# Another step order in the fourth layer's attention, and six PSUM banks in turn in the drains of the third and fourth layer

**Profile.** How to read it: one execution, slowest core, us unless ns; L and a number is a source line. 1 busy time by engine, 2 the same in 40 slices (tenths; PEclk the granted TensorE clock), 3 DMA queues, 4 the chain that set the end, 5 groups by cost and what they waited for, 6 DMA issues and landing times. The chain is left out here.

```text
span 1164.0 us, 22912 instructions
## 1 busy us (share of the span) xinstructions
PE 855.8 (74%) x7336; PEld 657.0 (56%) x7336; DVE 727.9 (63%) x1638; ACT 625.5 (54%) x1933; POOL 551.9 (47%) x596
## 2 busy tenths in 40 slices
PE   4778876995899999984005653689999899999417
PEld 2555555773566666663003443478777777777313
DVE  6999983774577777774941000467676676665675
ACT  4899984773687777781002221365555655555100
POOL 4888881556122222221015886465656656654101
PEclk9999997996899999997557776799999999999557
DMA  8600000000000000003102334400000000000202
GB/s 273 170 0 0 0 2 1 1 1 1 1 1 2 0 0 0 0 2 90 55 10 62 53 55 64 108 1 1 2 1 0 0 0 0 1 1 1 73 1 77
DMA packets 44355, 32.32 MB, mean 28 GB/s; under 512 B 2950, under 2 KB 41126, under 8 KB 44294
## 3 DMA queue, kind: packets, MB, share of 16 engines
q1 hardware_dynamic: 38407, 27.10, 8.0%
q0 software_dynamic: 5888, 4.46, 2.8%
HBM read 18.56 MB, written 12.86 MB: 27 GB/s over the span
## 5 line engine op out<-in xcount | busy, mean ns | idle before, releaser
L994 ACT ACTIVATE arena<-ps,arena 128x256 f32<-128x256 f32 x256 | 117.9, 473 | 34.2 <-DVE arena L1490 20.2
L1991 PEld LDWEIGHTS ps<-arena 128*128 128x128 f32 x1024 | 120.7, 192 | 14.7 <-issue 9.9
L1991 PE MATMUL ps<-arena 128*128 128x128 f32 x1024 | 127.9, 278 | 0.3 <-POOL arena L684 0.3
L1964 PE MATMUL ps<-arena,wdn 128*128 128x256 f32 x512 | 123.0, 384 | 3.7 <-POOL wdn L665 3.0
L916 ACT ACTIVATE arena<-ps,arena 128x256 f32<-128x256 f32 x256 | 118.3, 486 | 4.0 <-DVE arena L1274 3.5
L573 POOL TENSOR_TENSOR rrs<-rve,work 128x1 f32<-128x1 f32 x64 | 35.2, 550 | 147.4 <-DVE rve L1234 147.4
L1964 PEld LDWEIGHTS ps<-arena,wdn 128*128 128x128 f32 x512 | 94.6, 193 | 15.4 <-POOL wdn L665 3.5
L1274 DVE TENSOR_REDUCE arena<-ps 128x4 f32<-128x1024 f32 x64 | 78.1, 1222 | 17.5 <-PE ps L1828 17.1
L1490 DVE TENSOR_REDUCE arena<-ps 128x4 f32<-128x1024 f32 x64 | 77.6, 1212 | 14.3 <-PE ps L1964 14.1
L985 ACT ACTIVATE wdn<-ps 128x512 f32<-128x512 f32 x64 | 38.2, 597 | 85.4 <-PE ps L1991 85.4
L684 POOL TENSOR_TENSOR arena<-wpost,arena 128x512 f32<-128x512 f32 x64 | 66.6, 1041 | 31.6 <-DVE arena L1482 31.3
(11 more groups left out here) (304 smaller groups left out, 2228.5 us busy)
## 6 DMA issues: line engine op xcount, KB each, us to landing
rows_d<-big SPq DMA_DIRECT2D x2, 2048.0 KB, 8.7
big<-sums_d SPq DMA_DIRECT2D x4, 768.0 KB, 9.2
big<-in_x SPq DMA_DIRECT2D x4, 512.0 KB, 8.4
sums_d<-wdn SPq DMA_DIRECT2D x1, 2048.0 KB, 10.6
sums_d<-tt SPq DMA_DIRECT2D x1, 2048.0 KB, 15.5
out<-wdn SPq DMA_DIRECT2D x8, 256.0 KB, 2.1
arena<-in_wup SPq DMA_DIRECT2D x8, 170.5 KB, 2.3
wdn<-in_wdn SPq DMA_DIRECT2D x1, 1360.0 KB
```

The costliest lines, as they stand in the source:

```text
L994: act.activation(p3[:, u, h, :], ps[:, 2 * u + h // 2, (h % 2) * HW:(h % 2 + 1) * HW], ACT.Exp, bias=mx3[:, u, h:h + 1], accum_out=sm3[:, ...
L1964: ins = pe.matmul(ps[:, 2 * u + t // 2, (t % 2) * HW:(t % 2 + 1) * HW], qx3[:, bu, 4 * c4 + t, :, :].rearrange("p h q -> p (h q)"), qk3[:, ...
L1991: pe.matmul(ps[:, 4 + kt, t * P:(t + 1) * P], p3[:, pc % 2, t, kt * P:kt * P + P], mix3[:, pc % 2, t, :], start=True, stop=True).then_inc( ...
```

**Starting point.**

| what | value |
|---|---|
| time, median of 3 | 1171.25 us (1171.22 to 1171.36) |
| profiled execution | 1166.13 us, span 1164.0 us |
| PE, DVE, ACT, POOL busy, whole span | 855.8, 727.9, 625.5, 551.9 us |
| 760 to 1060 us (fourth layer's attention): PE busy of 300 | 277.5 us (92.72 + 91.17 + 93.65) |
| the same stretch: DVE, ACT, POOL busy | 202.2, 169.4, 181.4 us |
| the same stretch, PE matmuls idle before L1927, L1934, L1947 | 14.5, 4.6, 3.4 us |
| granted TensorE clock in it | 1.00 |
| 1080 to 1100 us (end of the drain and after it): PE, DVE busy of 20 | 9.83, 11.80 us, clock 0.55 |

**Computes.**

```python
t = t + _L2_attn_ref(_ln_t(t), ...)      # third layer: attention
t = t + _L2_ffn_ref(_ln_t(t), ...)       # router: softmax(xf @ W_router), 32 experts
t = t + _L3_attn_ref(_ln_t(t), ...)      # fourth layer: attention
t = t + _L3_ffn_ref(_ln_t(t), ...)       # gates: x @ gate_w, sinkhorn, 8 experts

def _L3_attn_ref(x, Wq, Wkv, Wo, bo, Wpre, Wpost):   # 8 heads of 16
    q, k, v = ...                                    # x @ Wq.T, x @ Wkv.T
    q = q * cos + rotate_half(q) * sin               # rotary, k too
    dots = einsum('bhid,bhjd->bhij', q, k) * scale
    dots = einsum('bhij,gh->bgij', dots, Wpre)       # heads are mixed
    attn = softmax(dots, axis=-1)
    attn = einsum('bhij,gh->bgij', attn, Wpost)      # and mixed again
    out = einsum('bhij,bhjd->bhid', attn, v)
    return out(as rows) @ Wo.T + bo
```

**Patch.** In the fourth layer's step, POOL copies the next batch's input (`l3_h`) at the start of the step instead of behind the mixing matrix and `l3_qx`, and does the inverse root and the kept copy of a tile at the end of the step instead of at its start. DVE takes the row maxima first, then the reciprocals, then the logits, and only then the rotary embedding (`l3_rotary`); before it was reciprocals, rotary, maxima, logits. A tile's statistics move from the step of its total to the step behind (`at[9]`), ahead of the copies, and its norm to `at[10]`. In the drains of both layers (no chunk at `at[0]` nor at `at[3]`) the projection, transpose and logits of a tile no longer use bank 7 alone but banks 4 and 5, 0 and 1, 2 and 3, by the tile's parity, with waits to match, and its statistics are ahead of the logits of the tile before.

```diff
+        def row_banks(at, tile):
+
+            if at[0] is None and at[3] is None:
+                u = tile[1]
+                return 4 + u, u, 2 + u
+            return 7, 7, 7
...
@@ POOL
             def l3_step(*at):
                 cur, prev = at[:2]
-                row_rs(1, row_tile(at[9]))
-                row_keep(1, row_tile(at[10]))
+                if cur is not None and cur[1] % 4 == 0:
+                    b = 2 * cur[0] + cur[1] // 4
+                    if not isinstance(b, int) or b + 1 < B:
+                        if cur[1] == 4:
+                            pool.wait_ge(ln["aTs"], LN_END["aTs"] + cur[0] + 2)
+                        l3_h(b + 1, 1 - cur[1] // 4)
                 if prev is not None:
...
-                    if s % 4 == 0 and more:
-                        if s == 4:
-                            pool.wait_ge(ln["aTs"], LN_END["aTs"] + k + 2)
-                        l3_h(b + 1, 1 - s // 4)
                     if s % 4 == 2 and more:
                         l3_rope(b + 1, 1 - s // 4)
                     if s % 4 >= 2 and more:
                         l3_qx(b + 1, 1 - s // 4, s % 4 - 2)
+                row_rs(1, row_tile(at[9]))
+                row_keep(1, row_tile(at[10]))
...
@@ ACT
-                    act.activation(raT[:, :], ps[:, 7, P:2 * P], ACT.Copy).then_inc(rn["aTs"], 1)
+                    act.activation(raT[:, :], ps[:, row_banks(at, tile)[1], P:2 * P], ACT.Copy).then_inc(rn["aTs"], 1)
...
@@ DVE, third layer
-                row_logits(0, row_tile(at[11]))
+                if at[3] is not None:
+                    row_logits(0, at)
                 if row_tile(at[9]) is not None:
                     row_stats(0, row_tile(at[9]), l2["t2"])
+                if at[3] is None:
+                    row_logits(0, at)
                 if tile8 is not None:
                     r = tile8[0]
                     dve.wait_ge(l2["proj"], r + 1)
-                    row_total(tile8, ps[:, 7, 0:C], a0, l2["t2"])
+                    row_total(tile8, ps[:, row_banks(at, tile8)[0], 0:C], a0, l2["t2"])
...
@@ DVE, fourth layer
+                if cur is not None:
+                    k, s = cur
+                    m, u, b = 8 * k + s, s % 2, 2 * k + s // 4
+                    more = not isinstance(b, int) or b + 1 < B
+                    dve.wait_ge(l3["sc"], L2_END["sc"] + m + 1)
+                    dve.tensor_reduce(mx3[:, u, :], ps[:, 2 * u:2 * u + 2, :].rearrange("p a (h k) -> p (a h) k", k=HW), AX.X,
+                                      ALU.max, negate=True).then_inc(l3["mx"], 1)
                 if prev is not None:
                     m, u = 8 * prev[0] + prev[1], prev[1] % 2
                     dve.wait_ge(l3["exp"], L2_END["exp"] + 4 * m + 4)
                     dve.reciprocal(rc3[:, u, :], sm3[:, u, :]).then_inc(l3["rc"], 1)
-                if cur is not None:
-                    k, s = cur
-                    m, u, b = 8 * k + s, s % 2, 2 * k + s // 4
-                    more = not isinstance(b, int) or b + 1 < B
-                    if more and s % 4 == 1:
-                        l3_rotary(b + 1)
-                    dve.wait_ge(l3["sc"], L2_END["sc"] + m + 1)
-                    dve.tensor_reduce(mx3[:, u, :], ps[:, 2 * u:2 * u + 2, :].rearrange("p a (h k) -> p (a h) k", k=HW), AX.X,
-                                      ALU.max, negate=True).then_inc(l3["mx"], 1)
-                row_logits(1, row_tile(at[11]))
+                if at[3] is not None:
+                    row_logits(1, at)
+                if cur is not None and s % 4 == 1 and more:
+                    l3_rotary(b + 1)
+                if row_tile(at[9]) is not None:
+                    row_stats(1, row_tile(at[9]), l3["t4"])
+                if at[3] is None:
+                    row_logits(1, at)
...
-                    row_total(tile8, ps[:, 7, 0:C], tt, l3["t4"])
-                    row_stats(1, tile8, l3["t4"])
-                row_norm(1, row_tile(at[9]))
+                    row_total(tile8, ps[:, row_banks(at, tile8)[0], 0:C], tt, l3["t4"])
+                row_norm(1, row_tile(at[10]))
...
@@ PE
+                bank = row_banks(at, tile)[1]
                 pe.wait_ge(rn["a"], NT * call + r + 1)
-                if not (call == 0 and first(r, 1)):
+                if bank == 7 and not (call == 0 and first(r, 1)):
                     pe.wait_ge(rn["lgs"], NT * call + r)
-                pe.transpose(ps[:, 7, P:2 * P], ra[:, u, :], ident).then_inc(rn["aT"], 1)
+                pe.transpose(ps[:, bank, P:2 * P], ra[:, u, :], ident).then_inc(rn["aT"], 1)
...
                     pe.wait_ge(rn["aTs"], NT * call + r + 1)
-                    pe.matmul(ps[:, 7, HW:HW + w.shape[1]], raT[:, :], w[:, :], start=True, stop=True).then_inc(rn["lg"], 1)
+                    if bank != 7:
+                        pe.wait_ge(rn["lgs"], NT * call + r - 1)
+                    pe.matmul(ps[:, bank, HW:HW + w.shape[1]], raT[:, :], w[:, :], start=True, stop=True).then_inc(rn["lg"], 1)
...
@@ PE, fourth layer (the third in the same way)
                 if tile11 is not None:
-                    pe.wait_ge(l3["t4"], tile11[0] + 2 if row_tile(at[9]) else tile11[0] + 1)
+                    if at[0] is not None or at[3] is not None:
+                        pe.wait_ge(l3["t4"], tile11[0] + 2 if row_tile(at[9]) else tile11[0] + 1)
...
                 if tile8 is not None:
                     r, r2 = tile8
                     pe.wait_ge(l3["oTs"], L2_END["oTs"] + 2 * at[8][0] + at[8][1] // 4 + 1)
-                    if not first(r, 2):
+                    bank = row_banks(at, tile8)[0]
+                    if bank != 7:
+                        pe.wait_ge(l3["t4"], r - 1)
+                    elif not first(r, 2):
                         pe.wait_ge(rn["lgs"], NT + r - 1)
                     if cur is not None and more:
                         if s % 4 == 1:
                             pe.wait_ge(l3["turned"], b + 2)
                         else:
                             pe.wait_ge(l3["vs"], L2_END["vs"] + b + 2)
-                    pe.matmul(ps[:, 7, 0:C], oT3[:, r2 * P:r2 * P + P], mat("o3"), start=True, stop=True).then_inc(l3["proj"], 1)
+                    pe.matmul(ps[:, bank, 0:C], oT3[:, r2 * P:r2 * P + P], mat("o3"), start=True, stop=True).then_inc(l3["proj"], 1)
```

More of the change, by code:

```diff
@@ L865, in _, with row_aT @@
             a0 = big0[:, :].rearrange("p (t c) -> p t c", c=C)
-            def row_aT(call, tile):
+            def row_aT(call, at):
+                tile = row_tile(at[11])
                 if tile is not None:
@@ L890, in l2_step @@
                 cur, prev2 = at[0], at[2]
-                row_aT(0, row_tile(at[11]))
+                row_aT(0, at)
                 if at[4] is not None and at[4][1] % 4 == 3:
@@ L973, in l3_step @@
                     ln_channels(cur[0] + 1)
-                row_aT(1, row_tile(at[11]))
+                row_aT(1, at)
                 if cur is not None and cur[1] % 4 == 3:
@@ L1246, in row_norm, with row_logits @@
                                       rrs[:, u:u + 1], ALU.subtract, ALU.mult).then_inc(rn["a"], 1)
-            def row_logits(call, tile):
+            def row_logits(call, at):
+                tile = row_tile(at[11])
                 if tile is not None:
                     r, u = tile
+                    bank = row_banks(at, tile)[2]
                     dve.wait_ge(rn["lg"], NT * call + r + 1)
                     if call == 0:
-                        dve.tensor_tensor(lg[:, bass.ds(r, 1), :].rearrange("p o e -> p (o e)"), ps[:, 7, HW:HW + E2], rb[:, :],
+                        dve.tensor_tensor(lg[:, bass.ds(r, 1), :].rearrange("p o e -> p (o e)"), ps[:, bank, HW:HW + E2], rb[:, :],
                                           ALU.add).then_inc(rn["lgs"], 1)
                     else:
-                        dve.tensor_scalar(sk[:, bass.ds(r, 1), :].rearrange("p o e -> p (o e)"), ps[:, 7, HW:HW + E3], CLIP, None,
+                        dve.tensor_scalar(sk[:, bass.ds(r, 1), :].rearrange("p o e -> p (o e)"), ps[:, bank, HW:HW + E3], CLIP, None,
                                           ALU.max).then_inc(rn["lgs"], 1)
@@ L1763, in ln_transpose, with row_aT, row_logits @@
                 ins.then_inc(ln["aT"], 1)
-            def row_aT(call, tile):
-                r, u = tile
+            def row_aT(call, at):
+                r, u = tile = row_tile(at[11])
+                bank = row_banks(at, tile)[1]
                 pe.wait_ge(rn["a"], NT * call + r + 1)
-                if not (call == 0 and first(r, 1)):
+                if bank == 7 and not (call == 0 and first(r, 1)):
                     pe.wait_ge(rn["lgs"], NT * call + r)
-                pe.transpose(ps[:, 7, P:2 * P], ra[:, u, :], ident).then_inc(rn["aT"], 1)
-            def row_logits(call, tile, w):
+                pe.transpose(ps[:, bank, P:2 * P], ra[:, u, :], ident).then_inc(rn["aT"], 1)
+            def row_logits(call, at, w):
```

(27 more changed lines are left out.)

**Forecast.** The prediction took PE to set the pace in the fourth layer's attention. It summed 16.5 - 9.5 - 3.4 - 4.5 = -0.9 us to 1170.4 us, practically no change, with a range of 1164.5 to 1176.5 us.

**Effect.** About level: a run takes 0.44% more time than it did.

The changed kernel takes 1176.78 us (median of 19 runs, 1172.11 to 1181.67) against 1171.25 us before. The ratio to the kernel before is 1.0044, with a 95% interval of 1.0028 to 1.0059: slower by 0.44%, 5.2 us of 1171.25. The profiled execution took 1179.97 us, its span is 1177.9 us. That is the upper part of the kernel's own range, and not all of the difference of the two spans comes from the change: the last scores of the third layer already start 4.6 us later (table). The loop of the third layer, whose work the change leaves alone, took 222.8 us before, with a granted TensorE clock of 1.00 from 300 to 400 us, and 225.3 us after, with 0.96. In the loop of the fourth layer the granted clock is 1.00 from 760 to 1060 us in every trace of this case, and two traces with the same loop code differ by 0.2 us in its length.

A forecast was written before the change was run, and what follows sets the result against it.

The forecast's parts named there:

- TensorE sets the pace of this loop, and its idle time is the budget: Fourth layer's attention: PE works 277.5 of the 300 us from 760 to 1060, idling only before three groups of matmuls.
- The input copy at the start of GpSimd's step takes 9.5 us off the wait of the q product: Fourth layer's q product: its 14.5 us wait for POOL's copy ends with the logits copy instead, 0.63 less per batch, 15 batches.
- The earlier maxima take away the 3.4 us of waiting ahead of that product: Fourth layer, before the attention-times-v product: ACT finishes earlier, so PE's 3.4 us wait should go.
- The rotary embedding behind the maxima adds a wait of 1.27 us in 13 batches, 16.5 us: Fourth layer's rotary step: the projection waits for the shuffle to read bank 7; the first two batches have no tile yet.
- the 4.67 of the sum: Rotary step: scores, maxima, reciprocal, cosine, shuffle and hand-overs make 4.67 us before the projection, against 3.40 to its weights before.
- The third layer's drain gives 3 us: Third layer's drain, three tiles: statistics no longer behind the previous tile's logits, and no common bank 7, save 3 us.
- The fourth layer's drain gives 1.5 us: Fourth layer's drain, three tiles: the same statistics order and separate banks save 1.5 us.
- The strongest way to the slow side: New wait paid in full, drains give only 1 us, the 3.4 us stay: 1177 us; slower by over 0.2% had chance 0.27.

**Why the prediction was wrong.**

I had forecast 1170.4 us, practically no change, with a range up to 1176.5; the time is 1176.8, slower by 0.44% (interval 0.28 to 0.59%). Below, the loop is the fourth layer's attention from its first to its last scores, 322.3 us before and 331.2 after. It goes in cycles of eight steps, 0 to 7: 0 and 4 hold the q product, 1 and 5 the rotary embedding, 2 and 6 the first half of the product of attention and v.

**The main cause** is that VectorE's rotary embedding was put behind the row maxima. With that one call put back ahead of them, and all the rest of the change kept, the kernel took 1157.9 us, 0.97% faster than before, and the loop 313.7 us instead of 331.2. The 17.5 us are paid in two ways. First, the projection must wait until the embedding's shuffle has read the shared PSUM bank: 11.4 us of TensorE idle time that was not there, and the steps with the embedding 14.9 us longer in all. Second, the embedding now ran while GpSimd worked, which stretched its sine multiply to 1.42 us and made the row transposes late. This second part needs the reciprocals behind the maxima as well: with these alone put back, and the embedding left behind the maxima, the loop took 322.2 us, so it is 9.0 of the 17.5 us, and the kernel took 1168.4 us. The first part comes to less than its 14.9 us because the earlier maxima give some of it back: in that run the steps 2 and 3 were 6.0 us shorter than before.

Point by point:

- *TensorE sets the pace of this loop, and its idle time is the budget.* Right in the main. From 760 to 1060 us its idle time rose from 22.5 to 27.6 us, and nearly all of it stands ahead of named matmuls. The rest of the loop's 8.9 us is in matmuls that no longer overlap as before.
- *The input copy at the start of GpSimd's step takes 9.5 us off the wait of the q product, which the logits copy then ends.* Right, but 1.4 us too large: that idle time fell from 14.5 to 6.5 us, with the logits copy as the releaser, and the two steps that hold it got 8.1 us shorter. I had taken what would be left from the v product, whose waits are 0.30 to 0.42 us; in 8 of the 14 batches from 760 to 1060 us about 0.66 us are left ahead of the q product. But with this part alone in the kernel before, the kernel fell only to 1169.1 us, as TensorE then waited 7.1 instead of 3.4 us for ScalarE ahead of the product of attention and v.
- *The earlier maxima take away the 3.4 us of waiting ahead of that product.* Right for what it names: in step 2, where all of that wait was, 0.4 us of it are left, and the step got 2.9 us shorter. But 1.6 us of waiting appeared ahead of the same product in step 6, where there was none.
- *The rotary embedding behind the maxima adds a wait of 1.27 us in 13 batches, 16.5 us.* Right in mechanism, a little large: from the start of the scores to the projection's weights it is 4.52 us, not the 4.67 of the sum, and the two steps are 1.11 us longer each time, 14.9 us in all. In the step looked at, 0.85 of the 1.11 us is idle time (0.88 on average); the rest is in the projection itself, which no longer overlaps the matmuls ahead of it (0.16 us before) and takes 0.49 us instead of 0.39.
- *The third layer's drain gives 3 us.* Right, 3.2 us between the two traces. With one bank for all, as before, it was 0.8 us longer, so the banks have 0.8 us of it and the statistics ahead of the logits the rest.
- *The fourth layer's drain gives 1.5 us.* Wrong: it became 1.1 us longer. The statistics of a tile had moved behind the next step's logits and ahead of the copy of the mixed heads. The trace shows TensorE waiting 0.60 us for that copy in the drain, and the total of the third tile from the end 15.64 us behind the last scores instead of 14.66. From there to the end it is 9.89 us against 9.79, but with a mean granted clock of 0.60 against 0.70. Among traces in which the clock fell at nearly the same place, the drain is 0.6 us longer than with the drain code of before (25.53 against 24.91 us), and one bank in place of six makes it 0.6 us longer still. So the banks did gain 0.6 us, the later statistics cost more than that, and about half of the 1.1 us goes with the clock.
- *Missing from the sum: the stretched sine multiply, 9.0 us of the loop, 5.5 of them in step 6.* This is the step of the prediction that failed by most. The sum had no term for it: I took the durations of VectorE's operations from the old trace and moved only their start. With the reciprocals behind the maxima too, GpSimd's mixing matrix and qx multiply are released later and run beside the sine multiply. That takes 1.42 us instead of the 1.04 to 1.25 of before (1.38 and 1.40 in its first two steps; it was already overlapped in part), where it takes 0.69 alone. The total and the norm follow it in program order, and the row transpose, which had no wait before, begins 0.45 us later and without its weights loaded ahead. With the reciprocals put back ahead of the maxima the multiply took 0.69 us, step 6 lost 4.9 of its 5.5 us, the other steps 4.1 us, and the kernel took 1168.4 us, within 2.0 us of the forecast. With the statistics and the norm put back instead it took 1174.7 us, and step 6 kept 4.3 us: it is the delay of the total, more than the later norm, that holds the transpose.

The sum as it came out: -8.1 (q product) -2.9 -0.5 (steps 2 and 3) +14.9 (embedding) +5.5 (step 6) -3.2 and +1.1 (drains) = +6.8 us, against -0.9 forecast; 5.2 us were measured over all runs. The strongest way to the slow side that I had named, 1177 us, lay outside my own range. It gave the right time by luck and for the wrong reason: it kept the 3.4 us of waiting, most of which went, and let the drains give 1 us, where the third layer's alone gave 3.2 and the fourth's gave nothing.

Among the parts of the change, two pairs depend on each other. The rotary embedding and the reciprocals behind the maxima cost 9 us more together than the embedding alone (331.2 against 322.2 us of loop). And the earlier copy of the input gives 3.0 us of loop alone, since part of what it takes away comes back as a wait for ScalarE; where the maxima come early that wait is gone (step 2 got shorter by 2.9 us, where with the copy alone it got 3.8 us longer). What stays open is what the rest of the change gives with both the embedding and the reciprocals put back ahead of the maxima, and why the q product starts 0.34 us behind the end of the logits copy in 8 of 12 batches, where the v product starts 0.10 us behind it; neither was tried.

**What to carry to other kernels.**

Before an operation is moved back in one engine's order, ask which other engine waits for it inside the same step, and whether it holds a shared buffer: here the work that freed a PSUM bank had to come before the work that only fed the next step. Count also what it will then run beside: here a VectorE multiply with both inputs in SBUF took 1.42 instead of 0.69 us because a GpSimd multiply had begun just ahead of it, so a duration from the old trace holds only for the old neighbours. And when one part of a change gives less than the wait it takes away, look at the next wait of the same engine, which is where the rest went.

**What the runs showed of the hardware that was not expected.**

The same VectorE multiply of two SBUF tensors, 128 x 512 in float32, takes 0.69 us when GpSimd is idle (every one of 15 in the loop with the embedding put back ahead of the maxima, and every one of 15 with the reciprocals put back) and 1.42 us when GpSimd's multiply of the same size has begun 0.18 us ahead of it. It ends 0.54 us behind the end of GpSimd's multiply (943.30 against 942.76), as if most of its work had begun only then. In the kernel before, GpSimd's multiply had begun 0.20 to 0.56 us ahead, and the VectorE multiply took 1.40 to 1.04 us and ended 0.54 to 0.55 us behind GpSimd's each time. The cosine multiply of the same size, which reads one of its inputs from PSUM, is not touched: it takes 0.66 to 0.69 us beside GpSimd's mixing multiply and 0.68 without. GpSimd's multiply, the one that began first, keeps its 1.06 us.

The Trainium skill, "SBUF — State Buffer", section "Who interferes with whom", says that a VectorE instruction with two SBUF inputs contends with a GpSimd instruction that reads SBUF, and that the order of issue decides which of two contending instructions blocks. The trace agrees: the stretched multiply has both inputs in SBUF and began second, and the one with a PSUM input kept its time. The same section calls the pair of ports that the two engines share an exclusive lock. The trace comes near to that: the multiply ended 0.54 us behind GpSimd's, where a start only then would have made it 0.69. The profile counts the blocked time as busy time of VectorE, so it shows as a longer operation and in no list of waits.
